# Sending token rows to expert regions in DRAM instead of building tables and gathering rows

**Profiler page.** One profiled execution on the slowest core, in us unless ns is written; L12 is line 12 of the kernel. 1 busy time (PEld: TensorE's weight loads), 2 busy tenths in 40 slices (PEclk: granted clock), 3 DMA queues, 4 the chain that ended last, 5 costly groups with the idle time before them and its releaser, 6 DMA issues.

```text
span 775.4 us, 13226 instructions
## 1 busy us (share of the span) xinstructions
PE 691.4 (89%) x4126; PEld 394.4 (51%) x4127; DVE 442.4 (57%) x994; ACT 288.7 (37%) x482; POOL 375.1 (48%) x474
## 2 busy tenths in 40 slices
PE   8898999999999999978988899899999999999950
PEld 5542344444444444422376798665555555555530
DVE  4496888868886888662337895333333333333325
ACT  2422456646664666447822101122222222222215
POOL 5692233323332333223400262078888888888855
PEclk9955999999999999987989999999999999999985
DMA  5665243523343000700100000345455555555448
GB/s 210 162 172 147 86 137 67 200 47 150 99 141 68 4 2 3 154 18 28 56 28 0 1 1 28 122 69 81 81 82 83 83 83 82 84 85 81 81 75 304
DMA packets 40110, 67.61 MB, mean 87 GB/s; under 512 B 4955, under 2 KB 32387, under 8 KB 39147
## 3 DMA queue, kind: packets, MB, share of 16 engines
q1 hardware_dynamic: 24067, 44.88, 19.7%
q0 software_dynamic: 15168, 20.72, 16.4%
q10 hardware_dynamic: 832, 1.44, 0.5%
HBM read 41.99 MB, written 24.64 MB: 86 GB/s over the span
## 4 chain that ended last, share of the span: by engine, by line
PE 76%; DVE 14%; issue 4%; DMA 3%; ACT 2%; POOL 0%; SPq 0%; ACTq 0%; DVEq 0%; POOLq 0%
PE S2P L1067 15%; PE S1P L1080 11%; PE PVP L820 10%; PE S1P L795 9%; PE S2P L811 8%; DVE NM L1181 6%; PE S2P L975 4%; PE S1P L798 3%; PE S2P L983 2%; PE MIS L892 2%; PE S1P L994 2%; PE PVP L1039 2%; PE MIS L916 2%; DMA XT<-in_xT 1%; PE PVP L1059 1%
## 5 line engine op out<-in xcount | busy, mean ns | idle before, releaser
L1181 DVE TENSOR_REDUCE NM<-S1P 128x1 f32<-128x384 f32 (+2 forms) x352 | 203.6, 600 | 72.8 <-PE S1P L798 65.9
L637 ACT ACTIVATE ATT<-S2P 128x1024 f32<-128x1024 f32 (+1 forms) x192 | 164.0, 880 | 71.7 <-PE S2P L811 68.8
L548 POOL DMA_INDIRECT acc<-ATT,IDX x79 | 125.2, 1585 | 32.7 <-issue 22.9
L795 PE MATMUL S1P<-KS,QS 72*128 72x256 bf16 (+1 forms) x472 | 127.2, 315 | 8.6 <-DVE NM L1181 6.5
L514 POOL COPY VC<-VA 128x8 f32<-128x8 f32 x128 | 24.3, 190 | 227.1 <-ACT ATT L637 226.5
L1067 PE MATMUL S2P<-W,ATT 128*128 x316 | 114.1, 484 | 14.6 <-issue 8.5
L811 PE MATMUL S2P<-QS,KS 75*128 75x512 bf16 (+1 forms) x352 | 103.0, 373 | 5.8 <-ACT ATT L637 5.5
L537 POOL DMA_INDIRECT ATT<-x_rows,IDX x79 | 77.9, 987 | 50.1 <-issue 23.1
L820 PE MATMUL PVP<-ATT,VC 128*32 128x512 f32 (+3 forms) x1024 | 96.6, 457 | 0.2
L686 ACT ACTIVATE ATT<-S2P 128x176 f32<-128x176 f32 x79 | 25.0, 317 | 188.4 <-PE S2P L1067 188.4
L795 PEld LDWEIGHTS S1P<-KS,QS 72*128 72x128 bf16 x472 | 42.5, 99 | 102.2 <-DVE NM L1181 73.9
(11 more groups left out here) (192 smaller groups left out, 787.1 us busy)
## 6 DMA issues: line engine op xcount, KB each, us to landing
QS<-q_parts SPq DMA_DIRECT2D x21, 384.0 KB
W<-in_w SPq DMA_DIRECT2D x2, 3168.0 KB, 11.5
W<-acc SPq DMA_DIRECT2D x16, 256.0 KB, 5.4
q_parts<-W SPq DMA_DIRECT2D x12, 256.0 KB, 5.1
QS<-in_w SPq DMA_DIRECT2D x1, 2816.0 KB
k_parts<-W SPq DMA_DIRECT2D x24, 96.0 KB, 6.9
acc<-ZB SPq DMA_DIRECT2D x1, 2176.0 KB, 8.2
XT<-in_x SPq DMA_DIRECT2D x1, 2048.0 KB, 9.4
```

Of the source, the lines that this page charges most:

```text
L548: nc.gpsimd.indirect_dma_start(acc[m % 2], bass.IndirectOffsetOnAxis(IDX[:, m:m + 1], 0), YS[m % 4], None, compute_op=ALU.add).then_inc(ac ...
L637: nc.scalar.activation(dst, src, ACT.Exp, scale=SCALE).then_inc(exp_done, 1)
L795: nc.tensor.matmul(dst[:, h, :], qs[0:ROWS, slot, h0 + h, q * P:(q + 1) * P], KS[0:ROWS, slot, 0:w], start=(h == 0), stop=True, skip_group ...
L1181: nc.vector.tensor_reduce(NM[:, q, s % G * GH + h0:s % G * GH + h0 + nh], banks[i % len(banks)][:, 0:nh * w].rearrange("p (h k) -> p h k", ...
```

**Old kernel.**

| what | value |
|---|---|
| median of three runs | 780.93 us (778.52 to 793.6) |
| the profiled execution | 777.3 us, span 775.4 us |
| PE busy | 691.4 us (89%) |
| DVE busy | 442.4 us (57%) |
| ACT busy | 288.7 us (37%) |
| POOL busy | 375.1 us (48%) |
| mean granted clock of PE | 0.946 |
| last chain of work | PE 76%, DVE 14%, issue 4%, DMA 3%, ACT 2% |

**Reference program.**

```python
x = layernorm(x + attention(x))              # x: (4, 512, 256) f32, 32 heads of 8, 8 key groups, causal
scores = sigmoid(xt @ gate_w.T)              # xt: 2048 tokens x 256; 16 experts in 4 groups
group_scores = scores.reshape(T, 4, 4).max(-1)
masked = scores where the group is one of the 2 best, else 0
w, idx = top 4 of masked; w = w / w.sum()    # weights from the scores
y = sum over the 4 experts e of  w_e * (silu(xt @ W1[e].T) * (xt @ W3[e].T)) @ W2[e].T      # inner size 176
z = (silu(xt @ Ws1.T) * (xt @ Ws3.T)) @ Ws2.T                                               # inner size 352
x = layernorm(x + y + z)
```

**Change tried.** Every token row is extended by its token number and its 16 expert weights (273 words instead of 256). There is one region of 2048 + 128 rows in DRAM for each expert. Once tokens are routed, POOL sends each row to its next place in the regions of its four experts: 64 indirect DMAs without an add, of 128 rows each. SP writes 128 padding rows behind the end of each region. A tile is then a stretch of 128 rows at a computed address, which SP loads by a plain DMA into one of eight buffers; the token numbers for the scatter at the end are those that came with the rows, and the weight of a row is picked on DVE by a product with the expert's one-hot row and a sum. Gathers, one-hot tables and list building on PE go. The first twelve token tiles (three batches) are transposed and routed in the last attention groups, the last four as before among the shared expert's units. The sigmoid is done as an exponential on ACT with an add and a reciprocal on DVE. The loops over tiles on PE and DVE are unrolled, and PE reads a tile's expert number two tiles ahead.

```diff
@@ SP
+            sp.wait_ge(tabs_ready, 1)
+            for e in range(E):
+                row = sp.value_load(PADU[0:1, e:e + 1], min_val=e * REGION, max_val=e * REGION + TOKENS)
+                sp.dma_start(xs_d[ds(row, P), :], PADX[:, :]).then_inc(pads_in, 16)
             sp.wait_ge(sh_yused, NT)
-            sp.dma_start(acc[0][0:TOKENS, :].rearrange("(t p) d -> p t d", p=P), X1[:, :, :]).then_inc(
+            sp.dma_start(acc[0][0:TOKENS, :].rearrange("(t p) d -> p t d", p=P), SHO[:, :, :]).then_inc(
                 res_out, 16)
+
+            sp.wait_ge(zeroed, 48)
+            sp.wait_ge(pads_in, 16 * E)
+            sp.wait_ge(rows_in, 16 * TJ)
+            for n in range(TILES):
+                if n >= BUFS:
+                    sp.wait_ge(acc_done[n % 2], 16 * ((n - BUFS) // 2 + 1))
+                row = sp.value_load(ADR[0:1, n:n + 1], min_val=0, max_val=SPARE)
+                sp.dma_start(XS[n % BUFS], xs_d[ds(row, P), :]).then_inc(xs_in[n % BUFS], 16)
@@ POOL
-            for c in range(NT // CH):
-                pool.wait_ge(hi_made, c + 1)
-                nc.gpsimd.tensor_tensor(RH[c % 2][:, :, HI:2 * HI], OHHI[c % 2], ...
-            pool.wait_ge(idx_ready, 1)
-            for b in range(NB):
-                pool.wait_ge(x1_out[b], 16)
-            AHEAD = 5
-            for n in range(TILES + AHEAD):
-                if n < TILES:
-                    if n >= 4:
-                        pool.wait_ge(xT_ready, n - 3)
-                    nc.gpsimd.indirect_dma_start(XS[n % 4], None, x1_scr,
-                                                 bass.IndirectOffsetOnAxis(IDX[:, n:n + 1], 0)).then_inc(
-                                                     xs_in[n % 4], 16)
-                m = n - AHEAD
-                ...
+            def send_rows(r):
+                pool.wait_ge(pu_ready, r + 1)
+                for t in range(RT[r].t0, RT[r].t0 + RT[r].n):
+                    for j in range(TOPK):
+                        nc.gpsimd.indirect_dma_start(xs_d, bass.IndirectOffsetOnAxis(PU[:, t, j:j + 1], 0),
+                                                     X1E[:, t, :], None).then_inc(rows_in, 16)
+            send_rows(0)
+            send_rows(1)
+            pool.wait_ge(res_out, 16)
+            pool.wait_ge(zeroed, 48)
+            for n in range(TILES):
+                if n >= 2:
+                    pool.wait_ge(acc_done[n % 2], 16 * (n // 2))
+                pool.wait_ge(ys_ready, n + 3)
+                nc.gpsimd.indirect_dma_start(
+                    acc[n % 2], bass.IndirectOffsetOnAxis(XS[n % BUFS][:, D:D + 1].bitcast(U32), 0), YS[n % 4], None,
+                    compute_op=ALU.add).then_inc(acc_done[n % 2], 16)
@@ PE: attention's end, router, shared expert
                     pv(s, 1)
+                    if NB * G - 4 <= s < NB * G - 1:
+                        pair(2 * (s - NB * G + 4))
                     pv(s, 2)
+                    if NB * G - 4 <= s < NB * G - 1:
+                        pair(2 * (s - NB * G + 4) + 1)
...
                 if s == NB * G - 1:
-                    pe.wait_ge(x1T_copied, 2)
-                    pe.wait_ge(x1_ready, NB - 1)
-                    transpose_x1(1, S1P)
+                    pe.wait_ge(x1T_copied, PAIRS_A)
+                    logits(0, TA, S1P[1])
                 group(s)
+            places(0, TGP[1][:, 0:TA * E])
...
             unit_h(0)
-            logits(0, NT - QT)
             pe.wait_ge(x1_ready, NB)
-            transpose_x1(NB - 1, (PVP, TGP[0]))
+            transpose_pair(TA, PVP)
+            transpose_pair(TA + 2, TGP[0]).then_inc(x1T_ready, 1)
             units(0, 1)
...
-            for c in range(NT // CH):
-                place_tables(c)
-                units(12 + c, 13 + c)
-            units(16, UNITS)
+            units(5, UNITS)
@@ PE: tiles
-            LOOPED = (TILES - 3) // 4 * 4
-            with pe.Fori(0, LOOPED // 4) as i:
-                ...
+            for n in range(TILES):
                 p = n % 2
                 if n + 1 < TILES:
-                    tile_h(n + 1, 1 - p, expert(one(n + 1)))
+                    tile_h(n + 1, 1 - p, of[n + 1])
+                if n + 3 < TILES:
+                    of[n + 3] = expert(slice(n + 3, n + 4))
                 if n + 2 < TILES:
-                    pe.wait_ge(xs_in[(n + 2) % 4], 16 * ((n + 2) // 4 + 1))
-                    tile_x(n + 2, p, (n + 2) % 4)
+                    rows_there(n + 2)
+                    tile_x(n + 2, p, (n + 2) % BUFS)
                 tile_g(n, p)
-                tile_y(n - 1, 1 - p, expert(one(n - 1)))
+                if n >= 1:
+                    tile_y(n - 1, 1 - p, of.pop(n - 1))
@@ DVE: end of attention
-            normalise(0)
-            group(NB * G - 4)
-            normalise(1)
-            ...
+            for i in range(b):
+                normalise(i)
+            for i in range(b):
+                copy_pair(2 * i)
+                copy_pair(2 * i + 1)
+                group(NB * G - 4 + i)
+            choose(0)
             group(NB * G - 1)
-            copy_x1T(2)
+            dve.wait_ge(ids_ready, 1)
+            weigh(0)
+            place(0, TGP[1][:, 0:TA * E])
             for hd in range(2):
                 residual(b, hd, S1P[hd])
@@ DVE: last batch, units and tiles
+            units(0, 3)
+            choose(1)
+            units(3, 4)
+            weigh(1)
+            units(4, 5)
+            place(1, MIS[:, QT * E:2 * QT * E])
             units(5, 6)
...
+                link(nc.vector.tensor_tensor(WM[p], XS[n % BUFS][:, D + 1:XW], OHE[:, n, :], ALU.mult), False)
+            def weight(n, p):
+                link(nc.vector.tensor_reduce(WT[:, n:n + 1], WM[p], AXX, ALU.add), False)
```

More of the change, by code:

```diff
@@ L42 @@
 PAD = TOKENS
+REGION = TOKENS + P
+SPARE = E * REGION
+XW = D + 1 + E
+BUFS = 8
+TA = NT - QT
+PAIRS_A = TA // 2
 CW = (P, P, 2 * I - 2 * P)
@@ L177, in program @@
+        XS = [in_qs(XW) for _ in range(BUFS)]
+        OHE = in_qs(HI, E)
+        WM = [in_qs(E) for _ in range(2)]
         in_va = taker(VA[:, :, :].rearrange("p n v -> p (n v)"))
         SILS = [in_va(SB) for _ in range(2)]
[L179 to L204, removed]
+        class Routing:
+            def __init__(self, t0, n, big, one, two):
+                self.t0, self.n = t0, n
+                self.OHJ = big(n, TOPK, E)
+                self.TOPI = big(n, 8, dt=U32)
+                self.TOPF = big(n, 8)
+                self.WSUM, self.WREC = big(n), big(n)
+                self.SC, self.MSK = one(n, E), one(n, E)
+                self.GS, self.GR = one(n, 4), one(n, 4)
+                self.GA, self.GB = two(n, 4, 4), two(n, 4, 4)
+                self.TOP = two(n, 8)
@@ new lines, in program @@
+        in_ks = taker(KS[:, 3:G, :].rearrange("p s t -> p (s t)").bitcast(F32))
+        PU = in_ks(NT, TOPK, dt=U32)
+        last_x1T = [x1T[:, c, TA * P:NT * P] for c in range(KC)]
+        in_free = taker(ATT[:, 0:8 * D])
+        RT = [Routing(0, TA, in_ks, taker(last_x1T[0]), taker(last_x1T[1])),
+              Routing(TA, QT, in_free, in_free, in_free)]
+        CMP = in_free(E, E)
+        NEXP, KEXP, BASE, ENDS, STEP = (in_free(E) for _ in range(5))
+        PADF = in_free(E)
+        ADRF = in_free(HI)
@@ L205, in program @@
+        in_tail = taker(ATT[:, 8 * D + 2 * len(CW) * SB:])
+        LE = in_tail(HI, E + 1)
+        ADR = sb("ADR", [P, HI], U32)
+        PADU = sb("PADU", [P, E], U32)
         WT = sb("WT", [P, HI])
@@ L375, in _ @@
             sp.wait_ge(v_ready, NB)
-            sp.dma_start(XT[:, :].rearrange("p (n d) -> p n d", n=NT // 2), x_tiles).then_inc(ld_res, 16)
+            for q in range(2):
+                sp.dma_start(X1E[:, :, 0:D].rearrange("p (n q) d -> p q n d", q=2)[:, q],
+                             x_tiles[:, :, q * D:(q + 1) * D]).then_inc(ld_res, 16)
             for b in range(NB):
@@ L387, in _ @@
             maxima_out(4)
-            sp.wait_ge(zero_ready, 1)
-            zb = ZB[:, :]
-            zero = bass.AP(tensor=zb.tensor, offset=zb.offset, ap=[zb.ap[0], [0, NT + 1], zb.ap[1]])
+            sp.wait_ge(pad_ready, 1)
+            pad = PADX[:, 0:D]
+            zero = bass.AP(tensor=pad.tensor, offset=pad.offset, ap=[pad.ap[0], [0, NT + 1], pad.ap[1]])
             sp.dma_start(acc[1].rearrange("(t p) d -> p t d", p=P), zero).then_inc(zeroed, 16)
-            for rows in (acc[0], x1_scr):
-                sp.dma_start(rows[PAD:PAD + P, :], ZB[:, :]).then_inc(zeroed, 16)
+            sp.dma_start(acc[0][PAD:PAD + P, :], PADX[:, 0:D]).then_inc(zeroed, 16)
+            sp.dma_start(xs_d[SPARE:SPARE + P, :], PADX[:, :]).then_inc(zeroed, 16)
             next_stacks(7)
@@ L505, in _ @@
             lo(4)
+            pool.wait_ge(proj_ready, len(PAIRS))
+            pool.wait_ge(v_ready, NB)
+            nc.gpsimd.iota(XID, pattern=[[P, NT], [0, 1]], base=0, channel_multiplier=1).then_inc(ids_ready, 1)
+            pool.wait_ge(ids_ready, 1)
```

(210 more changed lines are left out.)

226 lines of the change are left out of this document (65 added, 161 removed).

**Effect.** Run time went down by 5.5%.

The changed kernel takes 737.13 us (median of four runs, 733.77 to 740.34), beside 779.72 us for the kernel before in the same session: a ratio of 0.9454, 95% interval 0.9411 to 0.9497. That is 5.5% less time. The forecast was 753 us. The four runs fall into two pairs, near 734 and near 740 us, and the profiled execution is of the first, so that the runs further down are compared with it by their profiled spans.

What follows compares the result with a forecast made beforehand. POOL was taken to bound the tiles at 3.17 us each; with PE then at 2.8 us, 79 times 0.35 gains about 28 us. 780.9 less 28 gives about 753 us, 8 in 10 between 735 and 776.

Steps and rivals of the forecast that it cites:

- 28 us for the tiles: Tile stage: 79 tiles, each 0.35 us faster, about 28 us gained.
- nothing for the rest: Ahead of the tiles: about 18 us of table rounds leave PE, little kept; first tile near 496 us as before.
- POOL bound the tiles: Tile stage before: POOL's scatter, gather and issue, back to back, set 3.17 us a tile, though PE looks busier.
- PE sets the pace afterwards: Tile stage after: POOL needs only 1.89 us a tile, so PE sets the pace at 2.8 us.
- The price of a row send: Ahead of the tiles: each of 64 row sends costs as much as a gather with issue, 1.28 us, 82 us together.
- the strongest way to a loss: Row sends cost 1.89 us each, like adding scatters: 121 us, tiles start near 527 us, about 784 us in all.
- hidden near 482: Ahead of the tiles: the row sends run from about 400 us, end near 482 us and hide.
- What holds the first tile: Start of the tiles: loads queue on SP behind the 2 MB shared-result store, so the first tile starts near 496 us.
- The last stage: End of the kernel, after the tiles: stays as it was.

**Why the prediction was right in its direction and in what bounds the tiles, and 16 us too slow.**

The main cause of the gain is the pace of the 79 expert tiles, which fell from 3.13 to 2.48 us a tile, 251.1 to 201.4 us of the profiled span. Two parts of the change make it: the gathers off POOL, and PE's loop over the tiles unrolled; the second pays only after the first. I had reckoned 28 us for the tiles and nothing for the rest. The tiles gave some 22 us more than that, and the stretches ahead of them and behind them took 6.3 us back.

- **That POOL bound the tiles was right.** POOL spent 1.59 us on an adding scatter, 0.98 us on a gather and 0.30 us of issue ahead of each, 3.17 us a tile, back to back. With the gathers alone replaced by plain loads of neighbouring rows, the kernel before fell from 778.84 to 747.41 us and to 2.73 us a tile. With a POOL fill per tile in the place of the gather, and no gather, the changed kernel went back to 3.11 us a tile and 781.22 us. So it was POOL's own time that held the pace; the fill brings it back without the gathers' DMA.
- **That PE sets the pace afterwards was right, but its floor was mis-sized.** I reckoned 2.8 us a tile, from two expert products 2.74 us apart at the beginning of the stage (the first scatter started between the two, at 505.97 us), and 28 us gained in all; the stage shrank by 49.7 us. Those two tiles already ran in PE's loop, and the 2.74 us held a gap of 0.38 and 0.37 us of "issue" before each tile's expert weights, on PE's weight loads in the kernel before:

```profile
504.66 0.89 PEld L1067 LDWEIGHTS S2P<-W,ATT 128*128 128x128 f32 x4 [0.38 <-issue]
...
507.38 0.89 PEld L1067 LDWEIGHTS S2P<-W,ATT 128*128 128x128 f32 x4 [0.37 <-issue]
```

I took it for PE's work. With plain loads and PE's loop unrolled the pace was 2.47 us and the time 726.64 us, 20.8 us less than with plain loads and the loop, and the gap was gone. The unrolling stood in the diff, and I gave it no term in the sum.
- **My first account of that gap was wrong.** I put it on PE's reading a tile's expert number right before the products that need it. With this late read put back into the changed kernel, loop unrolled, it took 733.86 us, a span of 732.3 us against 732.0. Which part of the loop costs the time (its branches, the register arithmetic, the read or the waits at register values) was not separated.
- **The two parts do not add up in any order.** With the unrolled loop and the early read but the gathers on POOL, the kernel took 784.73 us against 778.84, with 3.18 us a tile: POOL held it, and PE waited for the gathered rows.
- **The price of a row send was right, its start was not.** A send took 0.96 us and 0.30 us of issue, as the gather had, and not the 1.89 us of an adding scatter, which I had named as the strongest way to a loss. But the sends began at 411 us and not near 400, since DVE routes the three early batches from 395.5 to 411 us, and the last landed at 497.4 us instead of being hidden near 482.
- **What holds the first tile was wrong in name, and near in time by luck.** I expected the 2 MB store of the shared result, with the tile loads behind it in SP's queue, and the first tile near 496 us. The shared expert did end near 485 us, as forecast, and its store landed near 496 us; but the loads also wait for the row sends, and the last send landed 1.4 us after the store. The first tile came at 500.3 us. When the 48 early sends were held back by 23.0 us, the span grew by 21.2 us, so the sends hold the start. The same run shows what it is worth to send the early batches as soon as they are routed: without it the kernel took 754.65 us, against 737.13.
- **The last stage did not stay the same.** I expected it to. It is 2.4 us longer, 1.4 us of that behind the start of the last scatter. Why was not tried.

The new way of bringing the rows is not free. The kernel before with plain loads of (wrong) neighbouring rows and an unrolled loop, old router and tables kept, has a span of 724.1 us, 7.9 us below the changed kernel's 732.0. Its first tile comes at 495.9 us, and PE stands idle for 0.7 us before it; in the changed kernel PE stands idle for 15 us, from 485 to 500 us. So the removed tables and gathers on PE and POOL gave back nothing ahead of the tiles: POOL's sends stand where PE's tables stood.

**What to carry to other kernels.**

Look for the engine that goes from instruction to instruction with only its issue time between, and not for the largest busy share: here it was the bound at 81% busy. Once it is relieved, the next floor is the other engine's unbroken work, and a floor read from a few tiles can still hold a repeating "issue" gap that is no work; look at what stands between the instructions before taking their distance as a price. Work moved ahead of a stage (here 64 row sends) is only as well hidden as the step that releases it, so write down when its first instruction can start.

**What the runs showed of the hardware.**

A tile loop on PE, with its reads and waits at register values, cost about 0.26 us a tile beside the same products unrolled (2.73 against 2.47 us). Reading a number into a register right before its use cost nothing in the unrolled program (732.3 against 732.0 us of span).

PE's wait before the first tile also showed in its clock. The stretches 485 to 500 and 500 to 510 us of the changed kernel (the granted clock is the third figure from the end):

```profile
485.00:500.00 15.00, 0.14 (x1) 0.00 (x0) 0.42 (x1) 0.00 (x0) 7.48 (x8) 0.62 0.73 234
500.00:510.00 10.00, 8.85 (x29) 5.83 (x30) 3.57 (x16) 1.71 (x5) 0.00 (x0) 0.71 0.37 99
```

After the idle stretch the mean granted clock was 0.71 of full speed in the first 10 us of tiles, so in part the lower of its two levels, 1.2 instead of 2.4 GHz, and the first eight expert matmuls took 4.22 us. In the kernel before with plain loads and PE's loop unrolled, where PE paused for only 0.7 us, the clock was 1.00 in the stretches 485 to 497 and 497 to 510 us, and the first eight expert matmuls took twice 1.45 us.
